# The n gate of a GRU scan: the turned h_n moves from SBUF to a PSUM bank and r from PSUM to SBUF

### What is the reference?

```python
def _L1_cond_ref(initial_state, inputs, W_ih, W_hh, b_ih, b_hh):
    def cell(h, x):
        gi = x @ W_ih + b_ih
        gh = h @ W_hh + b_hh
        i_r, i_z, i_n = jnp.split(gi, 3, axis=-1)
        h_r, h_z, h_n = jnp.split(gh, 3, axis=-1)
        r = jax.nn.sigmoid(i_r + h_r)
        z = jax.nn.sigmoid(i_z + h_z)
        n = jnp.tanh(i_n + r * h_n)
        h_new = (1.0 - z) * n + z * h
        return (h_new, h_new)
    xs = jnp.swapaxes(inputs, 0, 1)
    _, hs = jax.lax.scan(cell, initial_state, xs)
    return jnp.swapaxes(hs, 0, 1)
...
    x = x + _L0_cond_ref(x, cond_2048, L0_cond_Wq, L0_cond_Wo)
    x = x + _L1_cond_ref(cond_2048, x, L1_cond_W_ih, L1_cond_W_hh, L1_cond_b_ih, L1_cond_b_hh)
```

### What was edited?

VectorE's transpose of h_n now writes into a new PSUM bank, `turned_n`, at every second column; the columns between stay zero from one memset. ScalarE's sigmoid of r now writes into SBUF, into `r_and_gi` beside gi_n. The n scan takes h_n (0, h_n, 0, h_n) as its factor and (r, gi_n) as its addend: each second value is h_n * r + gi_n. `gi_sum` loses one of its two banks; the first five shares still alternate, with `y_turned` as the second bank, and a later share waits until the copy of the share before it is done. One memset of the new bank is added ahead of the GRU, and `rows_zeroed` counts to 3.

```diff
--- before.py
+++ after.py
@@ -687,7 +687,7 @@
     states = sb("states", [P, D + 1, PARTS, B, PC, 3])
 
 
-    n_pairs = [sb(f"n_pairs_{p}", [P, D + DK // B, B, PC, 2]) for p in range(PARTS)]
+    r_and_gi = [sb(f"r_and_gi_{p}", [P, D, B, PC, 2]) for p in range(PARTS)]
     y = sb("y", [P, KF, CB])
     y_rows = sb("y_rows", [CB, T])
     early = sb("early", [P, PC])
@@ -700,14 +700,17 @@
 
     r_sums = [ps(f"r_sums_{i}") for i in range(2)]
     zn_sums = [ps(f"zn_sums_{p}") for p in range(PARTS)]
-    gi_sum = [ps(f"gi_sum_{i}") for i in range(2)]
+    gi_sum = ps("gi_sum")
     y_turned = ps("y_turned")
-
+    turned_n = ps("turned_n")
     turned = ps("turned")
     turned_r = [turned[:, 0:GATE].rearrange("p (o c) -> p o c", c=PC), late_turned_r]
     PAIRS = B * PC * 2
-    n_pre, r_pairs = ([turned[:, at + PAIRS * p:at + PAIRS * (p + 1)] for p in range(PARTS)]
-                      for at in (GATE, GATE + PARTS * PAIRS))
+    n_pre = [turned[:, GATE + PAIRS * p:GATE + PAIRS * (p + 1)] for p in range(PARTS)]
+    hn_pairs = [turned_n[:, PAIR * p:PAIR * (p + 1)] for p in range(PARTS)]
+
+    def gi_bank(i):
+        return y_turned if i < len(FIRST_SHARES) and i % 2 else gi_sum
 
     wih, whh = pre.wih, pre.whh
     h0_made, zeroed, rows_zeroed = sem("h0_made"), sem("zeroed"), sem("rows_zeroed")
@@ -801,15 +804,16 @@
 
             kind, n, m = SHARES[i]
             act.wait_ge(gi_summed, i + 1)
+            summed = gi_bank(i)
             if kind == "rz":
                 wait(act, biased, n)
-                act.activation(gi_rows[:, 0:PAIR], gi_sum[i % 2][:, 0:PAIR], ACT.Copy)
+                act.activation(gi_rows[:, 0:PAIR], summed[:, 0:PAIR], ACT.Copy)
                 act.activation(gi_rows[:, PAIR:ROW].rearrange("p (h n) -> p h n", h=PARTS)[:, :, 0:GATE],
-                               gi_sum[i % 2][:, PAIR:2 * PAIR].rearrange("p (h n) -> p h n", h=PARTS),
+                               summed[:, PAIR:2 * PAIR].rearrange("p (h n) -> p h n", h=PARTS),
                                ACT.Copy).then_inc(gi_made, 1)
             else:
-                act.activation(n_pairs[m // PC][:, chunk_steps(n), :, m % PC, 1],
-                               gi_sum[i % 2][:, 0:CB].rearrange("p (s b) -> p s b", s=CH), ACT.Identity,
+                act.activation(r_and_gi[m // PC][:, chunk_steps(n), :, m % PC, 1],
+                               summed[:, 0:CB].rearrange("p (s b) -> p s b", s=CH), ACT.Identity,
                                bias=bias_n[:, m:m + 1]).then_inc(gi_made, 1)
 
         def seeds_of(t):
@@ -834,7 +838,7 @@
             act.activation(y_rows[:, :], y_turned[:, :], ACT.Copy).then_inc(y_copied, 1)
 
         act.wait_ge(pre.loaded, 16 * pre.loads)
-        act.wait_ge(rows_zeroed, 2)
+        act.wait_ge(rows_zeroed, 3)
         evacuate(0)
         act.wait_ge(zeroed, 2 * PARTS)
         act.activation(early[:, :], z_triples[0][:, 0, :, 0], ACT.Sigmoid)
@@ -848,7 +852,7 @@
 
         def gate(p, t):
             act.wait_ge(r_turned[p], t + 1)
-            act.activation(r_pairs[p].rearrange("p (b c i) -> p b c i", b=B, i=2)[:, :, :, 1],
+            act.activation(r_and_gi[p][:, t, :, :, 0],
                            turned_r[p][:, 0:B, :], ACT.Sigmoid).then_inc(pairs_made[p], 1)
 
         def update(p, t):
@@ -888,6 +892,7 @@
         dve.wait_ge(pre.loaded, 16 * pre.loads)
         dve.memset(gi_rows[:, :], 0.0).then_inc(rows_zeroed, 1)
         dve.memset(turned[:, :], 0.0).then_inc(rows_zeroed, 1)
+        dve.memset(turned_n[:, :], 0.0).then_inc(rows_zeroed, 1)
         dve.tensor_copy(states[:, 0, :, :, :, 2], h0[:, :, :, :]).then_inc(h0_made, 1)
 
         def turn_r(t, p):
@@ -896,7 +901,7 @@
 
         def turn_n_and_z(t, p):
             dve.wait_ge(zn_done[p], t + 1)
-            dve.transpose(n_pairs[p][:, t:t + DK // B, :, :, 0].rearrange("p s b c -> p c (s b)"),
+            dve.transpose(hn_pairs[p].rearrange("p (o c i) -> p i c o", c=PC, i=2)[:, 1, :, :],
                           zn_sums[p][:, GATE:PAIR]).then_inc(pairs_made[p], 1)
             dve.transpose(turned_z[p][:, :, :].rearrange("p o c -> p c o"),
                           zn_sums[p][:, 0:GATE]).then_inc(z_turned[p], 1)
@@ -904,7 +909,7 @@
         def scan_n(t, p):
             dve.wait_ge(pairs_made[p], 2 * (t + 1))
 
-            dve.tensor_tensor_scan(n_pre[p], r_pairs[p], flat(n_pairs[p][:, t, :, :, :]), 0.0,
+            dve.tensor_tensor_scan(n_pre[p], hn_pairs[p][:, 0:PAIRS], flat(r_and_gi[p][:, t, :, :, :]), 0.0,
                                    ALU.mult, ALU.add).then_inc(npre_made[p], 1)
 
         def scan_state(t, p):
@@ -942,19 +947,20 @@
         def input_share(i, f):
 
             kind, n, m = SHARES[i]
+            summed = gi_bank(i)
             if f == 0:
-                wait(pe, gi_made, i - 1)
+                wait(pe, gi_made, i - 1 if i < len(FIRST_SHARES) else i)
             first, last = f == 0, f == KF - 1
             if kind != "n":
                 for j in range(KF):
                     cols = 2 * PAIR * j
-                    mm = pe.matmul(gi_sum[i % 2][DK * j:DK * j + DK, 0:2 * PAIR],
+                    mm = pe.matmul(summed[DK * j:DK * j + DK, 0:2 * PAIR],
                                    xT[:, f, BLOCK * n:BLOCK * n + BLOCK, :].rearrange("p s b -> p (s b)"),
                                    wih[:, f, cols:cols + 2 * PAIR], start=first, stop=last)
             else:
                 for j in range(KF):
                     cols = RZ + P * m + DK * j
-                    mm = pe.matmul(gi_sum[i % 2][DK * j:DK * j + DK, 0:CB], wih[:, f, cols:cols + DK],
+                    mm = pe.matmul(summed[DK * j:DK * j + DK, 0:CB], wih[:, f, cols:cols + DK],
                                    xT[:, f, chunk_steps(n), :].rearrange("p s b -> p (s b)"), start=first, stop=last)
             if last:
                 mm.then_inc(gi_summed, 1)
```

### Where does the old version spend its time?

The page is one execution under the profiler, slowest core; times in us unless marked ns, Lnnn a source line. Parts: engine busy times, 40 slices in busy tenths (PEclk is TensorE's granted clock), DMA queues, the critical chain, the costliest instruction groups (busy, mean ns, idle before and its releaser), DMA issues.

```text
span 909.1 us, 58572 instructions; the slowest of 8 cores (904.0 to 909.1 us)
## 1 busy us (share of the span) xinstructions
PE 861.6 (95%) x26140; PEld 675.7 (74%) x26140; DVE 510.8 (56%) x2672; ACT 447.5 (49%) x2439; POOL 195.2 (21%) x612
## 2 busy tenths in 40 slices
PE   7898989999999999999999999999999999999997
PEld 3222368888888888878888888888888878787776
DVE  3767437555555555555555555555555555555554
ACT  1254545545454555554555555545455555545453
POOL 6276821111111111111111121111111211111111
PEclk9999999999999999999999999999999999999999
DMA  7785200000000000000000000000000000000000
GB/s 138 129 188 154 97 25 9 9 4 14 5 13 5 14 5 13 16 13 5 13 4 14 4 6 13 16 14 4 14 4 13 5 14 16 13 4 13 5 5 14
DMA packets 13919, 24.20 MB, mean 27 GB/s; under 512 B 1858, under 2 KB 10722, under 8 KB 13668
## 3 DMA queue, kind: packets, MB, share of 16 engines
q1 hardware_dynamic: 13668, 20.46, 9.9%
HBM read 9.91 MB, written 1.05 MB: 12 GB/s over the span
## 4 chain that ended last, share of the span: by engine, by line
PE 67%; DVE 12%; ACT 5%; issue 2%; ACTq 0%
PE zn_sums L976 33%; PE r_sums L976 29%; DVE turned L894 4%; DVE n_pairs L899 4%; ACT z_triples L856 3%; PE gi_sum L951 3%; DVE states L913 3%; ACT h_triples L859 2%; PE gi_sum L957 1%; DVE turned_z L901 1%; PE y_turned L969 0%; ACT L840 0%; ACT y_rows L834 0%; DVE y L737 0%; ACT r_sums L825 0%
## 5 line engine op out<-in xcount | busy, mean ns | idle before, releaser
L976 PE MATMUL zn_sums<-whh,states 128*2 128x128 f32 x16384 | 545.1, 273 | 0.2
L976 PEld LDWEIGHTS zn_sums<-whh,states 128*2 128x2 f32 x16384 | 411.8, 85 | 38.6 <-issue 1.0
L976 PE MATMUL r_sums<-whh,states 128*2 128x128 f32 x8192 | 319.3, 273 | 27.5 <-DVE states L913 25.9
L976 PEld LDWEIGHTS r_sums<-whh,states 128*2 128x2 f32 x8192 | 194.3, 85 | 101.0 <-DVE states L913 91.8
L784 POOL COPY h_triples<-states 128x4 f32<-128x4 f32 x512 | 97.0, 190 | 652.3 <-DVE states L913 652.3
L894 DVE STREAM_TRANSPOSE turned<-r_sums 128x64 f32<-128x64 f32 x256 | 67.9, 265 | 249.0 <-PE r_sums L976 249.0
L851 ACT ACTIVATE turned<-turned 128x4 f32<-128x4 f32 x256 | 41.0, 160 | 276.2 <-DVE turned L894 276.2
L856 ACT ACTIVATE z_triples<-turned_z 128x4 f32<-128x4 f32 x512 | 107.2, 209 | 101.5 <-DVE turned_z L901 101.5
L899 DVE STREAM_TRANSPOSE n_pairs<-zn_sums 128x64 f32<-128x64 f32 x512 | 155.5, 304 | 2.0 <-PE zn_sums L976 1.8
L913 DVE TENSOR_TENSOR_SCAN states<-z_triples,h_triples 128x12 f32<-128x12 f32 x512 | 94.0, 184 | 89.7 <-ACT h_triples L859 63.0
L901 DVE STREAM_TRANSPOSE turned_z<-zn_sums 128x64 f32<-128x64 f32 x512 | 106.4, 208 | 0.0
(11 more groups left out here) (91 smaller groups left out, 419.4 us busy)
## 6 DMA issues: line engine op xcount, KB each, us to landing
wih<-in_wih SPq DMA_DIRECT2D x4, 768.0 KB, 7.4
whh<-in_whh SPq DMA_DIRECT2D x4, 768.0 KB, 7.3
keys<-q_hi SPq DMA_DIRECT2D x12, 128.0 KB, 4.1
qrys<-q_hi SPq DMA_DIRECT2D x12, 128.0 KB, 4.3
even_seeds<-seed_rows SPq DMA_DIRECT2D x16, 96.0 KB
odd_seeds<-seed_rows SPq DMA_DIRECT2D x16, 96.0 KB
x_proj<-in_x SPq DMA_DIRECT2D x4, 256.0 KB, 3.8
keys<-q_mid SPq DMA_DIRECT2D x8, 128.0 KB, 4.5
```

Source lines behind the costliest of these rows:

```text
L976: mm = pe.matmul(bank[DK * j:DK * j + B, 0:PAIR], states[:, t, k // PC, :, k % PC, 2], whh[:, k, j, at:at + PAIR], start=False, stop=(k == ...
```

### What were the times without the change?

| before | |
|---|---|
| time, median of 3 runs | 909.75 us (908.95 to 910.24) |
| profiled execution: its time, its span | 911.0 us, 909.1 us |
| spans of the 8 cores | 904.0 to 909.1 us |
| granted TensorE clock, mean of each core | 0.995 to 0.998 |
| busy in the span: PE, VectorE (DVE), ScalarE (ACT), GpSimd (POOL) | 95%, 56%, 49%, 21% |
| chain of waits that ended last: PE, DVE, ACT | 67%, 12%, 5% |

### What did the forecast say?

The prediction took the scan to be bound by one step's latency, about 3.0 us, not by an engine. Its one counted gain, 256 times 0.01 us or 2.6 us, led to 907 us, range 896 to 918.

### What happened to the run time?

The edit saved 0.68% of the run time.

| | before | after |
|---|---|---|
| time, median | 909.75 us (908.95 to 910.25) | 903.25 us (902.3 to 904.2, 5 runs) |
| ratio to before | | 0.9932, 95% interval 0.9919 to 0.9944 |
| span of the profiled execution | 909.1 us | 900.5 us |
| transpose of n, mean | 304 ns | 265 ns |
| first to last transpose of n (start to start) | 774.1 us (129.3 to 903.4) | 767.2 us (127.7 to 894.8) |

The kernel became faster by 6.5 us. All ratios in this document leave out executions that were disturbed, on either side. Of the two profiled spans, 8.6 us apart, 6.9 us lie between the first and the last step of the GRU; that is 0.027 us per step.

What follows compares the result with a forecast made beforehand.

Steps and rivals of the forecast that it cites:

- the new duration: VectorE's transpose of n into PSUM: about 0.265 us, against 0.30 us to SBUF.
- what lies off the path: Sigmoid of r some hundredths slower but ending 0.33 us before the scan; single projection bank and memset: no cost claimed.
- the 0.04 us: Shorter transpose of n on VectorE: h_n there some 0.04 us sooner, most of it off the path.
- two grounds: VectorE's order stays, n scan 0.16 us after z; sigmoid of z does not read h_n and holds back the tanh.
- the one term: Issue gap behind the transpose of n, 0.18 against 0.16 us behind z: 0.01 to 0.02 us per step, 2.6 us at 0.01.
- the strongest way to slower: Wide-step PSUM write costs 0.03 us more, n scan slips in both halves: 15 us, 925 us; slower given 0.26.

### Why the direction and the range were right and the size was not

**The main cause.** The kernel went from 909.75 to 903.25 us (ratio 0.9932, 0.9919 to 0.9944) because VectorE's transpose of h_n, which writes 64 values per partition 16 bytes apart, takes 265 ns into PSUM and 304 ns into SBUF, and because the n scan, the tanh behind it and the state all waited for its end. With the turned h_n alone put back into SBUF and every other part of the change kept, the transpose took 304 ns again and the kernel the time of before (ratio 1.0, 0.9989 to 1.001).

**Right: the new duration.** The prediction took 265 ns for the transpose to PSUM from the transpose of r, which wrote to PSUM 8 bytes apart, though the new one writes 16 bytes apart. It measured 265 ns, and 265 ns also with the step halved. That the step does not matter in PSUM was an assumption; it held.

**Right: what lies off the path.** The slower sigmoid of r (207 ns instead of 178 in half 1) ended 0.31 us before the scan, and the single projection bank, r's place and the memset together cost nothing that can be measured: with the turned h_n alone put back into SBUF they are all still there, and the ratio to before was 1.0.

**Wrong: how much of the 0.04 us counts.** The prediction forecast 907 us, 2.75 us less, and the kernel gained 6.5 us. It put most of the 0.04 us off the path on two grounds and left 0.01 us per step, from a shorter gap between the starts of the transposes of n and z. That gap did not move (0.17 to 0.18 us in both kernels), so the one term that 907 us was added up from brought nothing. The gain came by the path that the prediction had ruled out; that the direction came out right is luck as far as the mechanism goes, and the range, 896 to 918 us, also held no change and a loss. Both grounds fell for the kernel before:

- The n scan, 0.16 us behind the transpose of z, was taken to be set by the order on VectorE. It waited for the end of the transpose of n, 0.04 us before the scan's start. Once the transpose of n was shorter, the scan started 0.13 us behind z. A gap between two neighbours on one engine was read as the engine's own pace when it held a wait.
- The sigmoid of z was taken to hold back the tanh. With that sigmoid and its wait taken out of the kernel before, the time stayed (ratio 1.0007, 0.9992 to 1.0021). The tanh started 0.04 us after the scan's end in the kernel before, and it is that end that it followed. The chain of waits had named the sigmoid since it stood in front of the tanh on ScalarE and ended after the tanh was issued; the chain is a reading, and removing the instruction is the test.

So a plain step went from 3.00 to 2.96 us. In 60 of the 256 steps a piece of a coming input projection, 256 columns wide, stands on TensorE in front of the next products, and those took 3.06 and 3.05 us: TensorE ends them. The 196 others at 0.04 us make 7.8 us; between the first and last step the two profiles differ by 6.9 us, and the medians by 6.5 us.

**Did not come: the strongest way to slower.** It was that a wide step costs 0.03 us more in PSUM and that the scan, right behind the end of n, slips in both halves. The wide step cost in SBUF: 304 ns at 16 bytes and 252 ns at 8 bytes, against 265 ns at both in PSUM. At 8 bytes PSUM was thus 13 ns slower than SBUF, not the 33 ns between the two transposes of r, which stand at different places in VectorE's order; what makes up the rest was not tested. Two things in this rival bear on the forecast. It let the scan follow the end of n, which the forecast denied, and the runs bear this out. And it added both halves, while the measured step did not: in each half the state came 0.04 us sooner behind the start of the transpose of n (0.73 us instead of 0.77, means of all steps), and a plain step became 0.04 us shorter, not 0.08.

The durations agree with the Trainium skill, "SBUF — State Buffer", section "Door 1: The DMA port swizzle", which gives SBUF 16-byte lines that want at least two accesses each for full speed, and PSUM lines of 8 bytes: an 8-byte step puts two fp32 values into each SBUF line and a 16-byte step one, while in PSUM each value has a line of its own at either step. That lines are the reason was not tested apart from the step.

**What ends the wait now.** With h_n in SBUF at an 8-byte step the transpose fell to 252 ns and the scan did not start sooner, 0.13 us behind the transpose of z as in the changed kernel; the ratio was 0.9924 (0.9904 to 0.9944), that of the changed kernel within the intervals. Another 13 ns off the transpose of n bought nothing that can be measured. In both kernels the tanh also starts at a fixed 0.11 us behind the sigmoid of z, against 0.14 us before. So in the changed kernel the order behind the work on z may set the scan and the tanh, as the prediction had it for the kernel before; the sigmoid of z was taken out only of the kernel before, so for the tanh this stays open.

### What carries over to other kernels?

When a small operation feeds a latency chain, look at the step of its output as well as at its size: VectorE's transpose of 64 values per partition took 304 ns into SBUF with the values 16 bytes apart, 252 ns with them 8 bytes apart, and 265 ns into PSUM at either step. Where an instruction starts 0.03 to 0.04 us after the end of a producer, and at a steady distance behind its neighbour on the engine too, either may be what it waits for; which one is seen only when one of the two is changed or taken out. Before multiplying a saving by all steps, count those that another engine ends.

### What did the runs show of the hardware that was not expected?

With the sigmoid of z taken out of the kernel before and its wait left in place, two waits stood in front of the tanh on ScalarE, and it started 0.10 us after the end of the scan that it waited for last; with that wait taken out as well it started 0.03 to 0.04 us after it. In 255 steps and two halves this made the kernel 2.1% slower than before (1.0208, 1.0186 to 1.023), although an instruction had been taken out; with one wait the time was that of before (1.0007, 0.9992 to 1.0021). Why a second wait costs this is not shown.
